# A layer-norm turn on VectorE and its two DMAs, moved one slot earlier in a fused attention and feed-forward kernel

## The diff under test

`b_turn` follows `b_norm` in the same slot of VectorE (28 and 32, before 29 and 33), ahead of that slot's `masked_scores`; the two DMAs stand one slot earlier in SyncE's order. The ScalarE split and `b_lo` stay where they were.

```diff
@@ SyncE
-                    for t, p, i in due(it, B_NORM, s, 4, -1):
+                    for t, p, i in due(it, B_NORM, s, 3, -1):
                         x2_in(t, i)
-                    for t, p, i in due(it, B_NORM, s, 2, -1):
+                    for t, p, i in due(it, B_NORM, s, 1, -1):
                         x2_out(t, i)
@@ VectorE
                     for t, p, i in due(it, B_NORM, s, 0, -1):
                         b_norm(t, p, i)
-                    for t, p, i in due(it, B_NORM, s, 1, -1):
                         b_turn(t, i)
```

## The computation

```python
x = L0_attn_x                                    # (8, 1024, 512) float32
x = x + layernorm(attn(layernorm(x), Wq, bq, Wk, bk, Wv, bv, Wo, bo))    # 16 heads of 32, sliding window of 256
x = x + layernorm(ffn(layernorm(x), fast_b, w_fc, w_proj, u, v, gate))
...
def ffn(x):                                      # bitlinear: ternary weight times a scale per row
    h = bitlinear(x, w_fc) + gate * (x @ v.T @ fast_b.T @ u.T)           # 512 -> 2048, rank 16
    r = maximum(h, 0)
    return bitlinear(r * r, w_proj)                                      # 2048 -> 512
```

## Baseline

| | |
|---|---|
| median of 3 launches | 2307.11 us (2306.12 to 2307.76) |
| the profiled execution's own time | 2306.12 us |
| its span | 2304.4 us |
| granted TensorE clock, mean | 0.989 |
| TensorE (PE) busy | 2199.3 us, 95% |
| VectorE (DVE) busy | 1791.4 us, 78% |
| ScalarE (ACT) busy | 1645.1 us, 71% |
| GpSimd (POOL) busy | 1487.8 us, 65% |
| chain that ended last | PE 80%, DVE 10%, issue 4%, ACT 4%, DMA 1%, POOL 1% |

### Profiler output for the unedited kernel

One profiled execution on the slowest core, in us unless ns is written; L12 is line 12 of the kernel. 1 busy time (PEld: TensorE's weight loads), 2 busy tenths in 40 slices (PEclk: granted clock), 3 DMA queues, 4 the chain that ended last, 5 costly groups with the idle time before them and its releaser, 6 DMA issues.

```text
span 2304.4 us, 61076 instructions
## 1 busy us (share of the span) xinstructions
PE 2199.3 (95%) x20149; PEld 1650.8 (72%) x20149; DVE 1791.4 (78%) x4619; ACT 1645.1 (71%) x4647; POOL 1487.8 (65%) x2570
## 2 busy tenths in 40 slices
PE   4779999999999999999999999999999999999887
PEld 3557777777777777777777777777777777777664
DVE  7887788877788777887788777888778887886764
ACT  3777777777677776777767776777767777777752
POOL 4456666776666676666667766667766666765553
PEclk8899999999999999999999999999999999999999
DMA  6333233223333323333332232332233233322211
GB/s 220 123 95 95 79 101 96 86 85 92 101 90 97 91 76 96 96 97 88 89 106 78 90 101 87 98 91 86 84 96 106 84 96 92 88 80 67 60 38 37
DMA packets 230587, 210.80 MB, mean 91 GB/s; under 512 B 34928, under 2 KB 170096, under 8 KB 229248
## 3 DMA queue, kind: packets, MB, share of 16 engines
q1 hardware_dynamic: 227584, 198.51, 29.2%
q10 hardware_dynamic: 2688, 8.39, 1.0%
HBM read 137.53 MB, written 67.17 MB: 89 GB/s over the span
## 4 chain that ended last, share of the span: by engine, by line
PE 80%; DVE 10%; issue 4%; ACT 4%; DMA 1%; POOL 1%; SPq 0%; DVEq 0%; POOLq 0%; ACTq 0%
PE Ab L634 19%; PE F L704 17%; PE F L731 13%; PE Cb L634 9%; PE Ob L624 7%; PE S L590 5%; PE Tb L606 5%; PE F L716 2%; DVE r L1298 2%; DVE yb L1253 1%; DVE turned L1182 1%; DVE Sm L1172 1%; DVE lnst L1191 1%; ACT Sm L852 1%; ACT PT L870 1%
## 5 line engine op out<-in xcount | busy, mean ns | idle before, releaser
L852 ACT ACTIVATE Sm<-Sm,nmax 128x384 f32<-128x384 f32 (+2 forms) x1024 | 585.2, 571 | 233.4 <-DVE nmax L1172 229.4
L870 ACT ACTIVATE PT<-Tb 128x384 f32<-128x384 f32 x896 | 438.8, 490 | 330.5 <-PE Tb L606 324.6
L1172 DVE CUSTOM_DVE_ANT_0 Sm<-S,mask,scales 128x384 f32<-128x384 f32 (+2 forms) x1024 | 566.4, 559 | 106.7 <-PE S L590 103.8
L704 PE MATMUL F<-x2T,t 128*128 128x256 f16 x4096 | 489.1, 272 | 0.0
L731 PE MATMUL F<-t,r 128*128 128x512 f16 x2048 | 483.0, 379 | 2.1 <-DVE r L1298 1.2
L704 PEld LDWEIGHTS F<-x2T,t 128*128 128x128 f16 x4096 | 398.0, 98 | 52.2
L634 PE MATMUL Ab<-xT,w_attn 128*128 128x256 f16 x2928 | 363.9, 274 | 4.3 <-DVE w_attn L1026 4.3
L1522 POOL TENSOR_SCALAR_AFFINE_SELECT PT<-PT 128x256 f32<-128x256 f32 x512 | 273.7, 539 | 112.5 <-ACT PT L870 110.9
L731 PEld LDWEIGHTS F<-t,r 128*128 128x128 f16 x2048 | 195.8, 97 | 199.4 <-ACT r L922 4.1
L590 PE MATMUL S<-QK 96*128 96x384 f16 (+2 forms) x1280 | 317.5, 281 | 19.8 <-DVE nmax L1172 17.1
L634 PEld LDWEIGHTS Ab<-xT,w_attn 128*128 128x128 f16 x2928 | 281.1, 98 | 54.2 <-issue 12.5
(11 more groups left out here) (199 smaller groups left out, 3333.4 us busy)
## 6 DMA issues: line engine op xcount, KB each, us to landing
QK<-qk_hop SPq DMA_DIRECT2D x768, 64.0 KB, 2.0
qk_hop<-qkp SPq DMA_DIRECT2D x128, 256.0 KB, 2.1
x<-in_x SPq DMA_DIRECT2D x64, 256.0 KB, 2.9
x_hop<-sq SPq DMA_DIRECT2D x256, 64.0 KB, 1.8
r<-x_hop SPq DMA_DIRECT2D x64, 256.0 KB, 2.7
out<-yb SPq DMA_DIRECT2D x64, 256.0 KB, 2.2
xa<-in_x SPq DMA_DIRECT2D x30, 512.0 KB, 3.7
xa<-in_xt SPq DMA_DIRECT2D x30, 512.0 KB, 4.7
```

The lines of the kernel that those rows point to most:

```text
L704: pe.matmul(Fb[b][:, half * STEP:(half + 1) * STEP], W["t1"][:, mc, k, :], x2T[:, part, k, :], start=(half == 0 and k == 0 and part == 0), ...
L852: act.activation(blk, blk, ACT.Exp, bias=nmax[:, hg % 2, j % 8:j % 8 + 1], scale=-1.0, accum_out=sums[:, hg % 2, j % 8:j % 8 + 1]).then_in ...
L870: act.activation(PT[:, tile % NPT].rearrange("p b n -> p (b n)"), Tb[:, 0:WIN], ACT.Exp, bias=1.0, scale=c_score).then_inc(M["T_exp"], 1)
L1172: v.tensor_tensor_reduce(Sm[:, j % NSM, c0:WIN], Sb[j % 2][:, c0:WIN], W["mask"][:, c0:WIN], W["c"][:, 3:4], 3e38, ALU.add, ALU.min, nmax[ ...
```

## Expected

The prediction took TensorE, busy 95%, to bound the kernel, with VectorE on the path at the first norm's masked read; 19 us plus 5 us, about 24 us on 2307, gave 2331, stated as 2330 us, range 2316 to 2337.

## On the chip

The kernel now needs 0.93% more time.

| | before | after |
|---|---|---|
| median of 4 launches | 2307.18 us | 2327.60 us (2326.81 to 2332.10) |
| ratio to before, 95% interval | | 1.0093 (1.0076 to 1.011) |
| span of the profiled execution | 2304.4 us | 2329.6 us |
| granted TensorE clock, mean | 0.989 | 0.988 |
| VectorE busy | 1791.4 us | 1798.1 us |

A forecast was written before the change was run, and what follows sets the result against it.

The forecast's parts named there:

- the wait row: TensorE waiting for VectorE's masked read in the slot of the first normalization: 31 times, about once a step, 17.1 us in all.
- Nothing pays it back: Slot after the norm loses the turn, but TensorE didn't wait there; transposed tile, a slot earlier, is used no sooner.
- just in time for tile 1: At tile 1's masked read: no loss in most steps, a few tenths of a us in steps that start a sequence.
- the delay at 0.8 us a step: Masked read after the first norm begins at 1.36 us instead of 0.54; 24 steps lose 0.8 us, 19 us.
- the gap of another dependent pair: On VectorE, about 0.11 us between end and start, so the turn starts 0.73 us after the norm.
- some slack: In the eight other steps a little slack before TensorE waits, so they lose about 0.6 us each, 5 us.
- The rival to the other side: VectorE's norm leaves its GpSimd overlap: 0.6 us saved on 32 norms, about 2297 us; chance of faster 0.05.

## Afterwards

### Why the prediction was right

**The main cause.** For tile 0 of a step, the turn (`b_turn`) of 0.70 us was put ahead of VectorE's read of a block of scores from PSUM (`masked_scores`), and TensorE needs that read before it can write the scores two slots on. In 23 of the 32 steps (those whose score blocks have the full 384 columns) TensorE was already waiting for it, in the seven that open a sequence it had almost no time to spare. The read came 0.75 us later (1.29 us behind the start of the norm instead of 0.54), TensorE's idle at that place grew from 0.41 or 0.42 us to 1.14 us in the 23 steps and from nothing to 0.51 us or more in the seven, and a step became 0.71 us longer. With the turn put behind that read, still in the earlier slot, the kernel took 2307.05 us, against 2307.24 us of the kernel before beside it and 2327.60 us of the changed one: all of the loss hangs on the order of these two instructions.

**The bound was read from the slot, not from the averages.** VectorE was busy 78% of the span, TensorE 95%, which taken alone says that 0.7 us on VectorE is free. The prediction went by the wait row instead: TensorE idle 0.41 us before the scores, released by VectorE's masked read, about once a step. That was the right place, but that the number of waits, 31, is close to that of the steps was luck: 23 of them stand at this place, 9.4 of the 17.1 us, and eight elsewhere, seven of these in the first 172 us. All waits of TensorE for such reads went from 17.1 us to 36.9 us in the whole span, 19.8 us more beside a loss of 20.4 us. That the idle there counts in the time was shown from the other side too: with the norm itself moved behind the read, and the turn left in the slot after, the kernel took 2300.23 us, 7 us less than before.

**"Nothing pays it back" held.** The slot after the norm lost the turn, and VectorE was level again to 0.1 us one read later, but TensorE does not wait in that slot, so it could not use it. The turned tile is ready earlier, tile 0's by 0.4 us (the turn starts 0.65 us after the norm instead of 1.07), and it is used no sooner: ScalarE waited for its DMA twice before and after (14.9 and 15.1 us). Tile 1's turn comes earlier by 2.5 us (1.25 us after its norm instead of 3.80), and with that turn alone moved nothing was gained, 2306.56 us.

**The DMA order costs nothing.** The prediction gave SyncE's edit no term. With that edit undone, and the turn ahead of the read, the kernel took 2327.39 us, the same as with both edits.

**Tile 1 costs nothing; here the prediction had the margin wrong.** It expected the read to be just in time for tile 1 in most steps, with a few tenths of a microsecond lost in the steps that open a sequence. With only tile 1's turn moved ahead of its read the kernel took 2306.56 us (ratio 0.9996, 0.9987 to 1.0006): no loss can be seen. The read is not just in time there: its result is ready 2.0 us before the scores that need it (1260.59 and 1262.58), and 1.3 us before them where a sequence opens (1193.38 and 1194.70). The changed kernel agrees: from tile 0's norm to tile 1's it takes 6.42 us in a step with a full mask, before 5.70 us, and from tile 1's norm to the next tile 0's 64.18 us, before 64.17 us. The whole growth lies behind tile 0's norm.

**The sizes and the counts were a little off.** The prediction set the delay at 0.8 us a step in 24 steps and 0.6 us in the eight that open a sequence, in all 24 us. The first was too large: it took the gap of another dependent pair on VectorE, 0.11 us between end and start, but the turn started 0.03 us after the norm's end, so the delay was 0.75 us and the idle grew by 0.72. The second was too small: those steps were thought to have some slack; they had hardly any, and grew by 0.68 us from the norm to the scores. Measured in the steady part it is 0.71 us for each step on average (273.54 us for four steps instead of 270.70). And the steps are 23 and seven, not 24 and eight, since at the first and the last norm of the kernel no scores wait for the read. Thirty times 0.71 is 21.3 us; the medians differ by 20.4 us. The profiled execution grew by more, 25.2 us of span, and was itself 3.7 us above its median. Of these 25.2 us, 2.6 us were there at the first norm, before any turn (it starts at 174.85 us instead of 172.25), and 21.9 us were added from the first norm to the last; why the time to the first norm differs between two executions stays open.

**The rival to the other side did not occur.** The prediction named as the strongest way to a faster kernel that the regrouping shortens the norm, which runs at 0.62 us or at up to 1.49 us depending on what GpSimd does beside it. The norm's median was 1.20 us before and after. It is a median over both tiles: tile 0's norm takes 0.62 us in 23 of 32 steps and tile 1's 1.20 or 1.22 us in 28, in both kernels, so in those 23 steps there was next to nothing to save. The regrouping put the turn behind the norm and left what stands ahead of it alone, so the norm met the same work of GpSimd.

### What to carry to other kernels

An engine that is 78% busy on average can be the one that sets the time in one slot of each step; the row to look for is an idle of the bottleneck engine, released by it, once per step. At such a place the order of two instructions decides: whatever is put ahead of the one that is waited for is paid in full (here 0.7 us for 0.70 us of work, in 30 steps), and work that nobody waits for belongs behind it. Follow also which slot's read each block of scores needs: the same turn ahead of tile 1's read cost nothing, as there were 2.0 us to spare. Ask also where the freed time lands: moved out of a slot in which nobody waits, it is worth nothing, and moved into the next tight slot, as with the norm behind the read, it gives back part of the gain.

### What the runs showed of the hardware that was not expected

A dependence between neighbours on VectorE costs about a tenth of a microsecond here. Behind the norm of 0.62 us an instruction that does not need its result (the masked read) began 0.54 us after its start, before its end in the record; one that needs it (the turn) began 0.65 us after. The turn can start early too: put behind the masked read, whose result it does not need, it began at 1255.80, 0.07 us before the end of that read (0.60 us from 1255.27). The Trainium skill, Perfetto Trace Analysis, "Per-instruction lifecycle: what the profiler-reported window actually captures", says that the reported end of such an instruction includes the write's acknowledgment, while the next may begin to fetch when the ALUs are done; the overlap of 0.08 us agrees with that. The Trainium skill, VectorE: DVE Perf Modes, "The DRAIN you can't avoid", says of a chain of copies that a semaphore after each costs nothing extra. The masked read, which waits for semaphores that have long been raised, agrees with it; where the neighbour must wait for the result itself, the pair took 0.11 us longer from start to start.

The norm, one instruction on one shape, took very different times by what GpSimd had begun before it. With nothing on GpSimd it took 0.54 us (tile 1's in most steps of the kernel with the norm behind the masked read). For tile 0 it took 0.62 us in 23 of 32 steps, 1.10 us with the norm behind the masked read, where GpSimd's square of 1.04 us had begun first, and 1.49 us in the steps that open a sequence, where a GpSimd TENSOR_TENSOR of 1.70 us had begun first:

```profile
1197.74 1.70 POOL L1533 TENSOR_TENSOR x<-yb,x 128x512 f32<-128x512 f32 x1
1198.24 1.49 DVE L1266 TENSOR_SCALAR yb<-x,lnmv,lnrs 128x512 f32<-128x512 f32 x1
```

Those are the changed kernel's rows. In the kernel before, GpSimd around the norm of 0.62 us that began at 1254.05, and around tile 1's norm:

```profile
1253.52 0.87 POOL L1522 TENSOR_SCALAR_AFFINE_SELECT PT<-PT 128x256 f32<-128x256 f32 x1
...
1254.36 1.20 POOL L1539 TENSOR_TENSOR sq<-r 128x512 f32<-128x512 f32 x1
...
1259.53 1.15 POOL L1527 TENSOR_TENSOR qkp<-qk,qkp 128x512 f16<-128x512 f32 x1
1259.75 1.22 DVE L1266 TENSOR_SCALAR yb<-x,lnmv,lnrs 128x512 f32<-128x512 f32 x1
```

In all four cases the norm ended 0.28 or 0.29 us after the GpSimd instruction that had begun before it (1199.73 and 1199.44, 1254.67 and 1254.39, 1260.97 and 1260.68, 1254.43 and 1254.15). The square that began 0.31 us after the norm did not hold the norm up, and took 1.20 us itself instead of 1.04. So what counts in these rows is which of the two began first, and not only that they overlap. The turn kept to 0.70 or 0.71 us wherever it stood. The Trainium skill, GPSIMD Engine Reference, "Specifications", says that GpSimd shares its SBUF interfaces with VectorE and that instructions of VectorE in a 2-port mode or with two SBUF inputs contend; the norm has one input in SBUF, so this would reach it only in a 2-port mode. Its lengths agree with that, and no run here shows its mode or takes GpSimd's work away.
